# Global attentions of an eight-core hybrid kernel: denominator rounds placed directly behind value rounds, and the short last chunk joined to the sixth value round

## The chip, the cores and the metric

The kernel runs on the 8 cores of one Trainium2 chip. Each core executes the same program on its own data, and no core reads what another has written. The metric is the device time of the slowest core, in microseconds. The median of the kernel before is 2709.31 us.

## The reference

The model takes an image x of shape (2, 64, 56, 56) and applies four layers; between them the image is read as 3136 tokens of 64 channels per batch. Only the two global attentions are touched here. Cut to what matters:

```python
x = x + neighbourhood_attention(_gn(x))
x = triplet_gates(x)
t = _to_tokens(x)
t = t + _L2_attn_ref(_ln_t(t), ...)   # 8 heads of 32: softmax(q k / sqrt(32)) v, then projection and gated feed-forward
t = t + _L2_ffn_ref(_ln_t(t), ...)    # 8 experts, top 2
t = t + _L3_attn_ref(_ln_t(t), ...)   # 8 heads of 8:  softmax(q k / sqrt(8)) v, projection
t = t + _L3_ffn_ref(_ln_t(t), ...)    # 8 experts, top 2
...
attn = jnp.einsum('bhnd,bhmd->bhnm', q, k) * scale
attn = jax.nn.softmax(attn, axis=-1)
out = jnp.einsum('bhnm,bhmd->bhnd', attn, v)
```

## The kernel before

Each core works through the layers one after the other. The function `attention` is called twice. The first call (tiles named `a_`, profile lines 1230 to 1510, head width 32) handles all 3136 queries of one batch in 8 heads of 7 steps, 56 steps of 448 queries. The second call (head width 8) handles 784 queries in 8 heads of 2 steps, 16 steps of 392 queries. In both, the 3136 keys are cut into NCH = 25 chunks of 128, the last of which has only 64 keys. One chunk of one step is a slot `n`; every engine's program is one loop over the slots, written out when the program is built, and a schedule by slot numbers decides what each engine does in which slot.

In a slot TensorE makes

- `scores(n)`, L1340: the transposed scores of one chunk, 128 keys by 448 queries, into psS, a ring of three PSUM banks. ScalarE takes the exponential (L1432) into `prob`, a ring of 16 buffers in SBUF.
- the items of the slot. Either a max item (L1325, for 128 queries against a block of 448 keys into psM; VectorE reduces it, L1462, and sends the negated maximum of each query into a row of the query operand), or a projection (L1312, two matmuls that make queries or keys of the next head; ScalarE copies the upper part, L1410, and VectorE subtracts for the lower part, L1455). There are 175 max items and 14 projections to the 175 slots of a head, so some slots have two items. psM is a ring of three buffers in the first call: item m waits until item m - 3 is done.
- bursts at certain slots. `weigh(g, r)`, L1355, is value round r of step g: four chunks of probabilities times their values, each into 32 partitions of psO, so that the four matmuls of a round use four column tiles of TensorE beside each other. `sum_weights(g, r)`, L1366, does the same with a column block of ones for the denominators: GpSimd first adds the probabilities of two chunks (L1233) into `sums`, a ring of 8, and four pair sums make one denominator round into psD. `last_chunk`, L1376, handles the 25th chunk: 112 queries to each of the four column tiles, for psO and for psD. Each of these float32 matmuls is carried out as two instructions, so that a round counts eight. (The second call has its denominators in the value matmuls and neither `sums` nor psD; APART tells the two apart.)

A step thus has six value rounds (ROUNDS), three denominator rounds (DENS), and one last chunk for each of psO and psD. ScalarE copies psO and psD to SBUF (`out`, L1416), SyncE stores them, and when the seven steps of a head are stored, VectorE finishes the head: it adds the denominators of the four sides (L1478), takes the reciprocal, adds the four sides of the output (L1491) and divides (L1498). These are placed by slot numbers counted from AFTER, which follows from LAST_END, the last slot at which a step's end does something. Each engine takes its instructions strictly in order; TensorE too starts its matmuls in order.

Of the kernel before, what the change touches and what calls it, by code (L numbers as in the profile page):

```python
# [24 lines left out]
NCH = -(-N // P)  # L25
# [1043 lines left out]
SIDES = P // COL  # L1069


def attention(nc, core, name, hd, Tk, Tq, steps, parts, V, part, part_den, den_rec, normed):
# [8 lines left out]
    APART = values_width(hd) == hd  # L1081
# [5 lines left out]
    QW = -(-NQ // QC) * QC  # L1087
    VN = values_width(hd)
    RING, PROBS, LAG = 3, 16, 4
    SUMS, DEN_LAG = 8, 6  # L1090
    O_RING = 3
    ROUNDS, PAIRS = NCH // SIDES, NCH // 2
    DENS = PAIRS // SIDES
    M_BUFS, GB = (3, 1) if APART else (2, 2)
    PIECE = hd * NQ // P
    DP = 112
# [52 lines left out]
    def at(lag):  # L1149
        out = {}  # L1150
        for g in range(STEPS):
            out.setdefault(NCH * g + lag, []).append(g)
        return out
    value_rounds = [at(SIDES * r + SIDES - 1 + LAG) for r in range(ROUNDS)]
    den_rounds = [at(2 * SIDES * r + 2 * SIDES - 1 + DEN_LAG) for r in range(DENS - 1)] if APART else []
    END, DEN_END = NCH - 1 + LAG, NCH + 6
    step_ends, copies = at(END), at(END)
    den_ends, stores = (at(DEN_END), at(DEN_END + 1)) if APART else ({}, at(END + 1))
    LAST_END = DEN_END if APART else END

    AFTER = NCH * steps + LAST_END + 1 - NCH
    T_LOAD, T_DEN, T_REC, T_REC_BACK, T_ADD, T_DIVIDE, T_NORMED = (AFTER + x for x in (1, 12, 13, 20, 15, 29, 30))
# [6 lines left out]
    with ExitStack() as ctx:  # L1169
# [8 lines left out]
        def pb(what, shape):  # L1178
# [3 lines left out]
        s_ready, exp_done, weighed, paired, den_summed, o_copied, d_copied = map(  # L1182
            sem, ("s_ready", "exp_done", "weighed", "paired", "den_summed", "o_copied", "d_copied"))
# [13 lines left out]
        if APART:  # L1197
            sums, D = sb("sums", [P, SUMS, TB]), sb("D", [P, O_RING, TB])
            ones, tail_ones = sb("ones", [P, COL]), sb("tail_ones", [P, COL])
            psD = pb("psD", [P, 512])  # L1200
        psS, psM, psO = pb("psS", [P, RING, 512]), pb("psM", [P, M_BUFS * GB, 512]), pb("psO", [P, 512])
# [16 lines left out]
        def _(pool):  # L1218
# [6 lines left out]
            for g in range(STEPS):  # L1225
                for i in range(PAIRS):
                    k, n = PAIRS * g + i, NCH * g + 2 * i
                    pool.wait_ge(exp_done, n + 2)
                    if k >= SUMS:

                        before, r = divmod(k - SUMS, PAIRS)
                        pool.wait_ge(den_summed, (DENS + 1) * before + r // SIDES + 1)
                    pool.tensor_tensor(sums[:, k % SUMS, :], prob[:, n % PROBS, :], prob[:, (n + 1) % PROBS, :],  # L1233
# [65 lines left out]
        @block.tensor  # L1299
        def _(pe):  # L1300
            def item(m):
                kind, u, what = items[m]
                if m >= M_BUFS:

                    pe.wait_ge(item_done, m - M_BUFS + 1)
                bank = GB * (m % M_BUFS)
                if kind == "project":
                    for i, job in enumerate(what):
                        x, j = jobs[job]
                        src, wd = (Tq, TB) if x == "q" else (Tk, KB)  # L1310
                        for half in range(2):
                            mm = pe.matmul(psM[:, bank + i, 0:wd], parts[:, u, int(x == "k"), half, :],  # L1312
                                           src[:, wd * j:wd * (j + 1)], start=(half == 0), stop=(half == 1))
                        mm.then_inc(projected, 1)
                    return
                if m == first_max[0] and PADS:
                    pe.wait_ge(cleared, PADS)
                if m == first_max[u]:

                    pe.wait_ge(hi_done, NJ * (u + 1))  # L1320
                    pe.wait_ge(item_done, last_project[u] + 1)
                first, end = segments[what[0]]
                for i, (c, kb) in enumerate(what[1]):

                    mm = pe.matmul(psM[0:QC, bank + i, 0:KB], QS[u % 2][SPLIT_ROWS, QC * c:QC * (c + 1)], KS[u % 2][SPLIT_ROWS, KB * kb:KB * (kb + 1)],  # L1325
                                   start=True, stop=True)
                mm.then_inc(max_ready, 1)

            def scores(n):
                g, c = divmod(n, NCH)  # L1330
                u, s = divmod(g, steps)
                if s == 0 and c == 0:

                    pe.wait_ge(hi_done, NJ * (u + 1))
                    pe.wait_ge(item_done, last_project[u] + 1)
                if c == 0:
                    row_wait(pe, g)
                if n >= RING:
                    pe.wait_ge(exp_done, n - RING + 1)
                pe.matmul(psS[:, n % RING, 0:TB], KS[u % 2][:, P * c:P * (c + 1)], QS[u % 2][:, TB * s:TB * (s + 1)],  # L1340
                          start=True, stop=True).then_inc(s_ready, 1)

            def values(g, c):
                first = (g // steps * NCH + c) * VN
                return V[:, first:first + COL]

            def weigh(g, r):

                pe.wait_ge(exp_done, NCH * g + SIDES * (r + 1))
                if r == 0 and g >= 1:  # L1350

                    pe.wait_ge(o_copied, g)
                for i in range(SIDES):
                    c = SIDES * r + i
                    mm = pe.matmul(psO[COL * i:COL * (i + 1), 0:TB], values(g, c), prob[:, (NCH * g + c) % PROBS, :],  # L1355
                                   start=(r == 0), stop=False, skip_group_check=True)
                mm.then_inc(weighed, SIDES)

            def sum_weights(g, r):

                pe.wait_ge(paired, PAIRS * g + SIDES * (r + 1))
                if r == 0 and g >= 1:

                    pe.wait_ge(d_copied, g)
                for i in range(SIDES):
                    mm = pe.matmul(psD[COL * i:COL * (i + 1), 0:TB], ones[:], sums[:, (PAIRS * g + SIDES * r + i) % SUMS, :],  # L1366
                                   start=(r == 0), stop=False, skip_group_check=True)
                mm.then_inc(den_summed, 1)

            def last_chunk(g, ps, w):  # L1370

                c, wd = NCH - 1, TB // SIDES
                pe.wait_ge(exp_done, NCH * (g + 1))
                for i in range(SIDES):
                    q = slice(wd * i, wd * (i + 1))
                    mm = pe.matmul(ps[COL * i:COL * (i + 1), q], w, prob[:, (NCH * g + c) % PROBS, q],  # L1376
                                   start=False, stop=True, skip_group_check=True)
                return mm
            for m in items_at(-1):
                item(m)  # L1380
            pe.wait_ge(cleared, len(clears))
            for n in range(SLOTS + LAST_END + 1 - NCH):
                if n < SLOTS:
                    scores(n)
                    for m in items_at(n):
                        item(m)
                for r in range(ROUNDS):
                    for g in value_rounds[r].get(n, ()):
                        weigh(g, r)
                for r, rounds in enumerate(den_rounds):  # L1390
                    for g in rounds.get(n, ()):
                        sum_weights(g, r)
                for g in step_ends.get(n, ()):
                    last_chunk(g, psO, values(g, NCH - 1)).then_inc(weighed, 1)
                for g in den_ends.get(n, ()):
                    sum_weights(g, DENS - 1)
                    last_chunk(g, psD, tail_ones[:]).then_inc(den_summed, 1)

        @block.scalar
        def _(act):  # L1400
# [17 lines left out]
            for m in items_at(-1):  # L1418
                take_upper(m)
            for n in range(SLOTS + LAST_END + 1 - NCH):  # L1420
                if n < SLOTS:
                    act.wait_ge(s_ready, n + 1)
                    if n >= PROBS:

                        act.wait_ge(weighed, n - PROBS + 1)
                        if APART:
                            g, c = divmod(n - PROBS, NCH)
                            if c < NCH - 1:
                                act.wait_ge(paired, PAIRS * g + c // 2 + 1)
                            else:  # L1430
                                act.wait_ge(den_summed, (DENS + 1) * (g + 1))
                    act.activation(prob[:, n % PROBS, :], psS[:, n % RING, 0:TB], ACT.Exp, scale=scale).then_inc(exp_done, 1)  # L1432
                    for m in items_at(n):
                        take_upper(m)
                for g in copies.get(n, ()):
                    act.wait_ge(weighed, NCH * (g + 1))
                    out(g, psO, O, o_copied)
                for g in den_ends.get(n, ()):
                    act.wait_ge(den_summed, (DENS + 1) * (g + 1))
                    out(g, psD, D, d_copied)  # L1440

# [676 lines left out]
```

## Time and profile before

| | |
|---|---|
| median of two runs | 2709.31 us (2706.95 to 2711.67) |
| the profiled execution | 2708.68 us, span of its slowest core 2706.9 us |
| spans of the eight cores | 2688.2 to 2706.9 us |
| TensorE matmuls, busy | 2343.4 us, 87% |
| VectorE, busy | 1743.2 us, 64% |
| ScalarE, busy | 1483.3 us, 55% |
| GpSimd, busy | 877.5 us, 32% |

Busy time is summed over all stages of the program. The first global attention occupies the stretch from about 716 to 1941 us, the second one from about 2330 to 2640 us. The start of a matmul tells more than its duration, since matmuls overlap and a duration contains the latency.

### The profile page before, as it was taken

Reading aid. Unit: us, or ns where it says so; the run is one execution under the profiler, and the core shown is the slowest. Engines: PE = TensorE matmul, PEld = TensorE weight load, DVE = VectorE, ACT = ScalarE, POOL = GpSimd, SP = SyncE. Lnnn points to the kernel's source line nnn. Section 1 sums busy time; section 2 is a strip of 40 time slices with the busy share of each in tenths; the row PEclk is TensorE's granted clock in tenths of the full one; section 3 lists DMA queues with packets and bytes.
Section 4 is the critical chain, followed back from the end, with each engine's and each line's share of the span. In section 5 each row is a group of like instructions: output and inputs, shape, how many; then the busy total and the mean of one; then the engine's idle time right before and its main releaser. Section 6 shows DMA issues by size and latency. Waiting matters only on the chain. (4 is left out here: it accounts for less than half of the span.)

```text
span 2706.9 us, 47108 instructions; the slowest of 8 cores (2688.2 to 2706.9 us)
## 1 busy us (share of the span) xinstructions
PE 2343.4 (87%) x16365; PEld 1377.9 (51%) x16365; DVE 1743.2 (64%) x4106; ACT 1483.3 (55%) x3217; POOL 877.5 (32%) x807
## 2 busy tenths in 40 slices
PE   3688888846999999999999999999676996999994
PEld 2577777625555454545455454554245554555542
DVE  5566666553777877787777878677234543888752
ACT  4377767612466666666666666666412542466661
POOL 1100010000566666666666666666400000100000
PEclk9798889855799999999999999999876995899995
DMA  4110101023001001010100101010113002000001
GB/s 148 52 41 35 44 34 42 14 35 65 4 12 37 23 12 48 12 48 12 43 17 12 48 14 50 12 43 18 49 53 65 1 1 59 4 18 15 13 18 28
DMA packets 97831, 87.61 MB, mean 32 GB/s; under 512 B 65176, under 2 KB 87674, under 8 KB 96034
## 3 DMA queue, kind: packets, MB, share of 16 engines
q1 hardware_dynamic: 97594, 84.59, 11.2%
q8 instruction: 132, 2.16, 0.3%
q14 instruction: 105, 0.86, 0.1%
HBM read 46.35 MB, written 26.63 MB: 27 GB/s over the span
## 5 line engine op out<-in xcount | busy, mean ns | idle before, releaser
L1432 ACT ACTIVATE a_prob<-a_psS 128x448 f32<-128x448 f32 (+1 forms) x1800 | 873.4, 535 | 556.3 <-PE a_psS L1340 544.8
L1462 DVE TENSOR_REDUCE a_part_max<-a_psM 128x1 f32<-128x448 f32 (+1 forms) x1600 | 1004.8, 673 | 262.2 <-PE a_psM L1325 256.0
L1233 POOL TENSOR_TENSOR a_sums<-a_prob 128x448 f32<-128x448 f32 x672 | 764.3, 1143 | 478.2 <-ACT a_prob L1432 474.9
L1340 PE MATMUL a_psS<-a_QS,a_KS 128*128 128x448 f32 (+1 forms) x1800 | 703.8, 404 | 14.6 <-DMA a_QS<-a_neg 9.1
L1325 PE MATMUL a_psM<-a_KS,a_QS 96*128 96x448 f32 (+1 forms) x1792 | 645.7, 390 | 20.1 <-DVE a_part_max L1462 13.6
L1340 PEld LDWEIGHTS a_psS<-a_QS,a_KS 128*128 128x128 f32 x1800 | 335.4, 189 | 453.5 <-ACT a_prob L1432 381.4
L1355 PE MATMUL a_psO<-a_prob,a_V 128*32 128x448 f32 (+1 forms) x3456 | 406.4, 542 | 0.0
L1325 PEld LDWEIGHTS a_psM<-a_KS,a_QS 96*128 96x128 f32 (+1 forms) x1792 | 337.0, 191 | 103.1 <-DVE a_part_max L1462 72.0
L511 ACT ACTIVATE na_S<-na_S,na_low 112x280 f32<-112x280 f32 x448 | 224.5, 524 | 130.9 <-DVE na_low L543 129.0
L434 PE MATMUL na_psS<-na_KS,na_QS 128*112 128x280 f32 x448 | 183.5, 411 | 70.3 <-DMA na_KS<-scratch_na_qk 70.1
L445 PE MATMUL na_psT<-ident,na_S 112*100 112x112 f32 (+1 forms) x1344 | 224.0, 283 | 10.0 <-ACT na_probT L499 8.4
L445 PEld LDWEIGHTS na_psT<-ident,na_S 112*100 112x100 f32 (+1 forms) x1344 | 158.6, 135 | 24.7 <-issue 12.4
L1366 PE MATMUL a_psD<-a_sums,a_ones 128*32 128x448 f32 x1344 | 161.1, 551 | 0.0
L434 PEld LDWEIGHTS na_psS<-na_KS,na_QS 128*112 128x112 f32 x448 | 88.6, 198 | 92.8 <-DMA na_KS<-scratch_na_qk 73.8
L964 POOL MEMSET m_Taug<- 1x3136 f32 (+1 forms) x2 | 3.4, 1724 | 399.5 <-POOLq L95 399.5
L543 DVE CUSTOM_DVE_ANT_0 na_S<-na_psS,T 112x280 f32<-112x280 f32 x224 | 96.5, 445 | 51.9 <-issue 51.1
L1355 PEld LDWEIGHTS a_psO<-a_prob,a_V 128*32 128x32 f32 x3456 | 68.1, 108 | 120.8 <-issue 83.5
L543 DVE CUSTOM_DVE_ANT_0 na_S<-na_psS,R 112x280 f32<-112x280 f32 x224 | 96.6, 444 | 41.8 <-issue 40.8
L1895 DVE TENSOR_TENSOR m_hidden<-m_gelu,m_pw 128x392 f32<-128x392 f32 x136 | 70.7, 559 | 65.6 <-PE m_pw L1784 54.7
L1455 DVE TENSOR_TENSOR a_KS<-a_psM,a_KS 32x448 fp32r<-32x448 f32 x112 | 67.8, 616 | 68.0 <-ACT a_KS L1410 67.2
L1831 ACT ACTIVATE m_gelu<-m_pu,m_b1s 128x392 f32<-128x392 f32 x136 | 73.2, 584 | 69.6 <-PE m_pu L1777 69.4
L499 ACT ACTIVATE na_probT<-na_psT 100x336 f32<-100x336 f32 x252 | 109.5, 434 | 0.6 <-PE na_psT L445 0.6
(273 smaller groups left out, 2135.8 us busy)
## 6 DMA issues: line engine op xcount, KB each, us to landing
scratch_a_part<-a_O SPq DMA_DIRECT2D x56, 224.0 KB
a_sides<-scratch_a_part SPq DMA_DIRECT2D x8, 1568.0 KB, 7.7
scratch_na_qk<-np_parts SPq DMA_DIRECT2D x14, 448.0 KB, 2.7
na_QS<-scratch_na_qk SPq DMA_DIRECT2D x32, 196.0 KB
na_KS<-scratch_na_qk SPq DMA_DIRECT2D x32, 196.0 KB
scratch_a_den<-a_D SPq DMA_DIRECT2D x224, 1.8 KB
a_QS<-a_neg SPq DMA_DIRECT2D x200, 0.5 KB, 2.0
a_rec<-scratch_a_rec SPq DMA_DIRECT2D x8, 392.0 KB
```

The costliest lines, as they stand in the source:

```text
L434: pe.matmul(psS[0:QT, s % BANKS, 0:KT], QS[b][:, QT * t:QT * t + QT], k[:, FIRST_Y[ty]:FIRST_Y[ty] + KY, FIRST_X[tx]:FIRST_X[tx] + KX], st ...
L445: mm = pe.transpose(psT[0:KX * r, s % BANKS, QT * n:QT * n + QT], S[:, s % RING, VR * n:VR * n + KX * r], core.ident[0:QT, 0:QT])
L499: return act.activation(out, in_, ACT.Copy)
L511: act.activation(S[:, s % RING, :], S[:, s % RING, :], ACT.Exp, scale=-1.0, bias=low[:, s % RING:s % RING + 1]).then_inc(exp_done, 1)
L543: dve.tensor_tensor_reduce(S[:, s % RING, :], psS[0:QT, s % BANKS, 0:KT], bias[hp % 2][:, place_of(*divmod(t, TILES_X)), :], 1.0, 3.0e38, ...
L1233: pool.tensor_tensor(sums[:, k % SUMS, :], prob[:, n % PROBS, :], prob[:, (n + 1) % PROBS, :], ALU.add).then_inc(paired, 1)
L1325: mm = pe.matmul(psM[0:QC, bank + i, 0:KB], QS[u % 2][SPLIT_ROWS, QC * c:QC * (c + 1)], KS[u % 2][SPLIT_ROWS, KB * kb:KB * (kb + 1)], star ...
L1340: pe.matmul(psS[:, n % RING, 0:TB], KS[u % 2][:, P * c:P * (c + 1)], QS[u % 2][:, TB * s:TB * (s + 1)], start=True, stop=True).then_inc(s_ ...
L1355: mm = pe.matmul(psO[COL * i:COL * (i + 1), 0:TB], values(g, c), prob[:, (NCH * g + c) % PROBS, :], start=(r == 0), stop=False, skip_group ...
L1366: mm = pe.matmul(psD[COL * i:COL * (i + 1), 0:TB], ones[:], sums[:, (PAIRS * g + SIDES * r + i) % SUMS, :], start=(r == 0), stop=False, sk ...
L1432: act.activation(prob[:, n % PROBS, :], psS[:, n % RING, 0:TB], ACT.Exp, scale=scale).then_inc(exp_done, 1)
L1462: dve.tensor_reduce(part_max[0:QC, seg[0] % 2, at:at + len(pairs)], psM[0:QC, bank:bank + len(pairs), 0:KB], AX.X, ALU.max).then_inc(item_ ...
```

## The change

Before, the denominator rounds have slots of their own (13 and 21 behind the step's begin, and 31 for the third with the last chunk of psD), the sixth value round stands at slot 27 and the last chunk of psO at slot 28. After, the value rounds stand at slots 7, 11, 15, 19, 23 and 28; the last chunk of psO follows directly on the sixth round; denominator rounds 0, 1 and 2 follow directly on value rounds 2, 4 and 5 (DEN_BURSTS), and the last chunk of psD directly on the third denominator round. O is copied at slot 28 as before, D at 29 instead of 31, and both are stored from slot 30 on (32 before; 29 before in the second call). LAST_END becomes 29 (31 before in the first call, 28 in the second), and with it the slots of a head's finishing move. The instructions themselves stay the same.

```diff
-    SUMS, DEN_LAG = 8, 6
+    SUMS = 8
...
+    DEN_BURSTS = [min(2 * r + 2, ROUNDS - 1) for r in range(DENS)]
...
-    value_rounds = [at(SIDES * r + SIDES - 1 + LAG) for r in range(ROUNDS)]
-    den_rounds = [at(2 * SIDES * r + 2 * SIDES - 1 + DEN_LAG) for r in range(DENS - 1)] if APART else []
-    END, DEN_END = NCH - 1 + LAG, NCH + 6
-    step_ends, copies = at(END), at(END)
-    den_ends, stores = (at(DEN_END), at(DEN_END + 1)) if APART else ({}, at(END + 1))
-    LAST_END = DEN_END if APART else END
+    END = NCH - 1 + LAG
+    bursts = [at(SIDES * r + SIDES - 1 + LAG) for r in range(ROUNDS - 1)] + [at(END)]
+    o_copies, d_copies, stores = at(END), at(END + 1) if APART else {}, at(END + 2)
+    LAST_END = END + 1
...
-                for r in range(ROUNDS):
-                    for g in value_rounds[r].get(n, ()):
+                for r, burst in enumerate(bursts):
+                    for g in burst.get(n, ()):
                         weigh(g, r)
-                for r, rounds in enumerate(den_rounds):
-                    for g in rounds.get(n, ()):
-                        sum_weights(g, r)
-                for g in step_ends.get(n, ()):
-                    last_chunk(g, psO, values(g, NCH - 1)).then_inc(weighed, 1)
-                for g in den_ends.get(n, ()):
-                    sum_weights(g, DENS - 1)
-                    last_chunk(g, psD, tail_ones[:]).then_inc(den_summed, 1)
+                        if r == ROUNDS - 1:
+                            last_chunk(g, psO, values(g, NCH - 1)).then_inc(weighed, 1)
+                        if APART and r in DEN_BURSTS:
+                            sum_weights(g, DEN_BURSTS.index(r))
+                        if APART and r == ROUNDS - 1:
+                            last_chunk(g, psD, tail_ones[:]).then_inc(den_summed, 1)
...
-                for g in copies.get(n, ()):
+                for g in o_copies.get(n, ()):
                     act.wait_ge(weighed, NCH * (g + 1))
                     out(g, psO, O, o_copied)
-                for g in den_ends.get(n, ()):
+                for g in d_copies.get(n, ()):
                     act.wait_ge(den_summed, (DENS + 1) * (g + 1))
                     out(g, psD, D, d_copied)
```

## Rows read from the trace of the kernel before

**Rows 1.** Windows, core 6, 1000 to 1800 us: busy us of PE, PEld, DVE, ACT, POOL; clock

```profile
1000.00:1800.00 800.00, 791.85 (x5123) 401.13 (x5123) 600.23 (x1050) 504.02 (x1045) 491.65 (x433) 1.00 0.09 27
```

**Rows 2.** Waits, 1000 to 1200 us: total us, times, longest

```profile
PEld a_psM L1325 <- DVE a_part_max L1462: 7.5, 20, 1.5
```

**Rows 3.** Order of time of PE around a lone value round: start us, us, what

```profile
1301.84 0.37 PE L1340 MATMUL a_psS<-a_QS,a_KS 128*128 128x448 f32 x1
1302.05 0.37 PE L1325 MATMUL a_psM<-a_KS,a_QS 96*128 96x448 f32 x1
1302.35 0.96 PE L1355 MATMUL a_psO<-a_prob,a_V 128*32 128x448 f32 x8
1303.24 0.47 PE L1340 MATMUL a_psS<-a_QS,a_KS 128*128 128x448 f32 x1
1303.55 0.37 PE L1325 MATMUL a_psM<-a_KS,a_QS 96*128 96x448 f32 x1
```

**Rows 4.** Order of time around the last chunks of psO and of psD

```profile
1310.61 0.36 PE L1325 MATMUL a_psM<-a_KS,a_QS 96*128 96x448 f32 x1
1310.90 0.40 PE L1376 MATMUL a_psO<-a_prob,a_V 128*32 128x112 f32 x8
...
1311.01 0.63 DVE L1462 TENSOR_REDUCE a_part_max<-a_psM 128x1 f32<-128x448 f32 x1 [0.46 <-PE a_psM L1325]
...
1311.23 0.47 PE L1340 MATMUL a_psS<-a_QS,a_KS 128*128 128x448 f32 x1
...
1312.65 0.96 PE L1366 MATMUL a_psD<-a_sums,a_ones 128*32 128x448 f32 x8
1313.43 0.37 PE L1376 MATMUL a_psD<-a_prob,a_tail_ones 128*32 128x112 f32 x8
1313.73 0.47 PE L1340 MATMUL a_psS<-a_QS,a_KS 128*128 128x448 f32 x1
```

**Rows 5.** Order of time of PE at the end of the last step

```profile
1938.65 0.96 PE L1355 MATMUL a_psO<-a_prob,a_V 128*32 128x448 f32 x8
1939.42 0.38 PE L1376 MATMUL a_psO<-a_prob,a_V 128*32 128x112 f32 x8
1939.62 0.94 PE L1366 MATMUL a_psD<-a_sums,a_ones 128*32 128x448 f32 x8
1940.37 0.38 PE L1376 MATMUL a_psD<-a_prob,a_tail_ones 128*32 128x112 f32 x8
```

**Rows 6.** Groups by line and form, 1000 to 1200 us: busy us, mean ns, idle before

```profile
L1340 PE MATMUL a_psS<-a_QS,a_KS 128*128 128x448 f32 x225 | 92.0, 409 | 0.0
...
L1491 DVE TENSOR_TENSOR a_whole<-a_whole,a_sides 128x784 f32<-128x784 f32 x3 | 4.2, 1389 | 0.0
L1491 DVE TENSOR_TENSOR a_whole<-a_sides 128x784 f32<-128x784 f32 x2 | 3.8, 1900 | 0.1
...
L1478 DVE TENSOR_TENSOR a_den<-a_den 112x28 f32<-112x28 f32 x6 | 2.8, 459 | 0.1
L1498 DVE TENSOR_TENSOR a_whole<-a_whole,a_rec 128x784 f32<-128x784 f32 x1 | 1.7, 1686 | 0.0
```

**Rows 7.** Order of time around a projection with no burst behind it

```profile
1262.68 0.56 PE L1312 MATMUL a_psM<-a_Tk,a_parts 128*128 128x448 f32 x2
...
1263.88 0.62 DVE L1455 TENSOR_TENSOR a_QS<-a_psM,a_QS 32x448 fp32r<-32x448 f32 x1 [1.56 <-ACT a_QS L1410]
...
1264.56 0.47 PE L1325 MATMUL a_psM<-a_KS,a_QS 96*128 96x448 f32 x1 [0.49 <-DVE a_QS L1455]
```

**Rows 8.** Order of time behind the first side's add of a finished head

```profile
1196.56 1.67 DVE L1462 TENSOR_REDUCE a_part_max<-a_psM 128x1 f32<-128x448 f32 x3
1197.22 0.47 PE L1325 MATMUL a_psM<-a_KS,a_QS 96*128 96x448 f32 x1 [1.16 <-DVE a_part_max L1462]
```

**Rows 9.** Order of time at slot 23 of a step

```profile
1306.19 0.96 PE L1355 MATMUL a_psO<-a_prob,a_V 128*32 128x448 f32 x8
...
1306.73 1.14 POOL L1233 TENSOR_TENSOR a_sums<-a_prob 128x448 f32<-128x448 f32 x1 [0.78 <-ACT a_prob L1432]
```

## The prediction

> **What bounds the kernel now.** I read the view by windows first, then the chain of waits, then the order of time of TensorE alone. The eight cores run the same program on their own data and meet nowhere, so one core is enough. Over 800 us in the middle of the first global attention TensorE is busy 791.85 us at a granted clock of 1.00, its 2.4 GHz level, VectorE 600 us, ScalarE 504 us, GpSimd 492 us [rows 1]. So TensorE sets the pace of this stage; its 56 steps take a good 1200 of 2707 us, 9 of them 200 us [rows 6], some 22 us each. The waits agree: TensorE's weight loads of max matmuls wait for VectorE's maxima only 7.5 us in 200 [rows 2]. The reader is to look next at when each matmul starts, since a matmul's own duration contains its latency.
>
> **What a burst costs.** In the plain rhythm of a slot a score matmul is followed after 0.21 us by a max matmul (1301.84 to 1302.05), and that after 0.21 us by the next score: 0.42 us a slot. A value round stands 0.30 us behind its max matmul instead of 0.21, the next score comes 0.89 us after its start, and the max matmul behind that after 0.31 instead of 0.21 [rows 3]. So a lone round costs 0.30 + 0.89 + 0.31 - 0.42 = 1.08 us. The last chunk alone (eight matmuls of 112 columns) costs 0.29 + 0.33 + 0.31 - 0.42 = 0.51 us, and as the tail of the third denominator round 0.30 us from its start to the next score [rows 4]. What a round costs when another follows directly is in the trace too: in the very last step, where no scores are left, the sixth value round, the last chunk, the third denominator round and its last chunk stand back to back, 0.77, 0.20 and 0.75 us from start to start, across psO and psD [rows 5]. That is exactly the new sixth burst. So every entry and exit of column-tile work costs about 0.09 + 0.12 + 0.10 = 0.31 us beside its columns.
>
> **The sum on TensorE.** By the code there are ten places per step at which a burst stands between scores: six value rounds, the last chunk, two denominator rounds, and the third denominator round with its last chunk (counting the last two apart gives the eleven of the description). Before: 8 x 1.08 + 0.51 + (0.30 + 0.77 + 0.30 + 0.31 - 0.42 = 1.26) = 10.41 us a step. After: three lone value rounds 3.24, two value rounds with a denominator round 2 x (1.08 + 0.77) = 3.70, and the last burst 0.30 + 0.77 + 0.20 + 0.75 + 0.30 + 0.31 - 0.42 = 2.21, together 9.15. That is 1.26 us a step, 70.6 us over 56 steps. Two corrections: the last three steps have no max matmuls or few, and there ScalarE is close behind TensorE; the very last step's end is joined already: minus 1.6. The second global attention (16 steps, no denominator rounds) only joins the last chunk to the sixth value round, 16 x 0.31 = 5 us; VectorE reduces two blocks at once there and is about as busy as TensorE lets it, so I take 3 (between 0 and 5). No instruction is added or removed.
>
> **What the bursts were good for.** The psM ring has three buffers: a max matmul waits until VectorE has reduced the one three items back. Reductions that stand behind each other start 0.53 us apart ((1.67 - 0.62)/2, the three reductions in [rows 8]), and TensorE makes one each 0.42 us. So between bursts VectorE falls behind and in each burst it catches up. A clean run of five slots just fits: a reduction begins 0.40 us after its matmul's start (1310.61 to 1311.01 in [rows 4]) and the matmul that takes its buffer can start 0.66 us after that (1196.56 to 1197.22 in [rows 8]), 1.06 in all against 1.25 for three slots, and the lag grows by 0.11 an item. A lone value round gives back four slots' lag. So the rounds' regular rhythm alone costs nothing. What doesn't fit is extra work in front of the reductions, and before the change a burst was never more than three slots off for most of it. Bursts stand now after slots 2, 3, 6, 7, 11, 13, 15, 19, 21, 23 of 25, and after the change after 3, 7, 11, 15, 19, 23. Two kinds of such work:
>
> (a) Projections of the next head, 14 a head. Such an item goes to ScalarE and then to VectorE before its buffer is free: started at 1262.68, subtraction at 1263.88, and the max matmul three items on started only at 1264.56, 0.66 us late [rows 7]. This happens where no burst stands between a projection and the third item after it. From the item schedule written out for a head: now at 1 of its 14 projections (step 3, slot 24, the one in the rows), after the change at 6 (slots 12, 50, 70, 79, 99 and 137 of 175). A projection in the middle of a run finds ScalarE a little later, some 0.1 us (my estimate: its exponentials stand behind each other there), but has a slot more of room where it is alone in its slot: about 0.55 us for three of the new ones, 0.66 + 0.12 to 0.22 for the two that share their slot with a max item, and 0.2 more for the old one, now two slots further from a burst: 3.4 us a head.
>
> (b) The finishing of the previous head on VectorE: three denominator adds of 0.46, a short reciprocal, the first side 1.90, two more sides 1.4 each, the division 1.69 us [rows 6]. Now one of them shows on TensorE: the 1.90 us add stands ahead of the reductions that begin at 1196.56, and the max matmul starts at 1197.22, 1.16 us of idle time ahead of it, 1.3 us late by the rhythm [rows 8]. These are moved two slots earlier, since the end of a step is (slot 29 of the step's count, not 31): to slots 17, 20, 24, 28 and 34 behind the step's begin. I walked slots 16 to 40 with the durations above: the denominators at 17 delay the reduction that max matmul 21 needs by 0.74 beyond the one burst at 19, and its two followers by 0.12 each; the first side at 20 lies under the long burst at 23 but for 0.2; the second side at 24 falls into the only run of five slots, together with a projection at slot 25, so that max matmul 28 is 1.5 late; the third side at 28 lies wholly under the new 2.21 us burst; the division at 34 costs 0.43 and 0.24. Sum 3.4 against 1.3 now, of which 0.55 is the projection counted in (a): 1.6 more.
>
> So VectorE takes back 3.4 + 1.6 = 5.0 us of the 8.8 (7 x 1.26) that a head gains, over seven heads some 35 us. Its bounds: nothing, if VectorE's extra work finds room that my walk doesn't see, and 8.8 a head, if every short lag is carried over into the following lone rounds.
>
> Here a rule of the Trainium skill speaks against the change. The page TensorEngine Tiling (Array Packing), Performance Considerations, PSUM Bottleneck, says that packing makes TensorE faster but not the emptying of PSUM, which may become the bottleneck then. The trace agrees in the small: a reduction each 0.53 us against a matmul each 0.42 us. Carried to the end it would be rival C below.
>
> **Moved steps and their queues.** A denominator round is now queued behind a value round, with scores behind both. Rounds 1 and 2 go two slots later, which only frees the sum buffers later: the pair sum that reuses them (slots 17 and later) needs scores that are not out yet, so GpSimd doesn't meet it. The third goes three slots earlier and needs the sum of chunks 22 and 23. That one starts now at 1306.73 and takes 1.14, so it ends 1.68 us after the burst of slot 23 begins (1306.19) [rows 9]; the new round comes 1.85 + 5 x 0.42 + 0.1 + 0.77 + 0.20 = 5.0 us after that. Margin 3.3 us: free. On ScalarE the copy of O waits inside the last burst, about 1.1 us in, and lies under the remaining 1.1 us; the copy of D comes a slot later, behind one exponential; scores may be three ahead, so both are hidden (if not, up to 0.5 us a step). The sixth value round is a slot later; the exponential that reuses its buffers is eight slots on. SyncE's stores come two slots earlier (one later in the second attention) and wait for nothing new.
>
> **The sum.** 70.6 - 1.6 + 3 - 35 = 37 us. The profiled execution took 2708.68 us for a span of 2706.9, and the median is 2709.31, so the same difference is taken off the median: 2672 us, 1.4% less.
>
> **Rivals.**
> A, the forecast: VectorE takes back 3 to 7 us a head: 2658 to 2687 us. For it: both kinds of stall can be seen today wherever no burst is near. Against: my 0.55 is half an estimate. Chance 0.50.
> B, the bursts' saving comes nearly whole: less than 3 us a head is lost, down to nothing: 2636 to 2658. For it: VectorE has 25% idle time, and a stall of one item takes away the next. Chance 0.28.
> C, VectorE's pace takes the place of the switches (the skill's rule in full): over 7 us a head is lost, 2687 to 2712. For it: three of six bursts are lone ones that give back only some 0.5 us. Against: TensorE would have to wait over 1.2 us a step, and its weight loads wait 0.8 today, a part of it hidden [rows 2]. Chance 0.18.
> D, slower: the third denominator round waits for GpSimd, and scores, maxima and everything behind them on TensorE with it. It costs nothing up to a lag of 3.3 us of the pair sums; to come out 2% slower than before it would have to eat 37 + 54 = 91 us, 1.6 us a step, so a lag of 4.9 us, four sums in the queue. GpSimd is busy 61% and would be 64%, and starts each sum at once today. 2763 us, chance 0.02.
> E, the bursts don't join: a switch from psO to psD, or of weights, drains TensorE as a switch to full tiles does. 2700 to 2712. Against: the 0.20 us from psO's last chunk to psD's round [rows 5]. Chance 0.02.
>
> **Chances and range.** Two per cent, about what a measurement of this kernel can tell from no change, is 54 us: 2655 and 2763. Below 2655 lies nearly all of B and a little of A: 0.30. Above 2763: 0.02. The rest 0.68. The range leaves out the outer part of C and the very edge of B: 2637 to 2697.
>
> **What the changed profile should show.** In the order of time of TensorE: six bursts a step, of eight, eight, sixteen, eight, sixteen and thirty-two matmuls; 0.77 between a value round's start and the denominator's; 9.15 us a step for bursts. In the waits: those of max matmuls on a_part_max and on a_QS or a_KS up from 7.5 us in 200 to about 14; a step near 21.6 us on average, with the longest where a head is finished. Wrong would make it: a denominator round that waits for a_sums, a score that waits for ScalarE behind the copies, or a granted clock below 1.00 in this stage.

## The result and the profile after

The changed kernel takes 2687.98 us (median of 11 runs) against 2710.95 (10 runs); the ratio of the runs is 0.9918, 95% interval [0.9905, 0.9931]. That is 23 us or 0.8% less; 2672 was forecast, and the measured time lies inside the stated range of 2637 to 2697. (Of most kernels here, the one before included, some executions are 2 to 7% longer, with a lower clock on one die or both; the medians count them, ratios and readings leave them out.) The profiled execution has a span of 2689.0 us, 17.9 less than before.

First the order of time of TensorE, core 5 of the changed kernel: a lone value round, one with a denominator round, and the end of a step.

```profile
1302.30 0.36 PE L1324 MATMUL a_psM<-a_KS,a_QS 96*128 96x448 f32 x1
1302.59 0.96 PE L1354 MATMUL a_psO<-a_prob,a_V 128*32 128x448 f32 x8
1303.48 0.47 PE L1339 MATMUL a_psS<-a_QS,a_KS 128*128 128x448 f32 x1
...
1308.55 0.96 PE L1354 MATMUL a_psO<-a_prob,a_V 128*32 128x448 f32 x8
1309.32 0.94 PE L1365 MATMUL a_psD<-a_sums,a_ones 128*32 128x448 f32 x8
1310.19 0.47 PE L1339 MATMUL a_psS<-a_QS,a_KS 128*128 128x448 f32 x1
...
1319.28 0.96 PE L1354 MATMUL a_psO<-a_prob,a_V 128*32 128x448 f32 x8
1320.05 0.38 PE L1375 MATMUL a_psO<-a_prob,a_V 128*32 128x112 f32 x8
1320.24 0.94 PE L1365 MATMUL a_psD<-a_sums,a_ones 128*32 128x448 f32 x8
1320.99 0.38 PE L1375 MATMUL a_psD<-a_prob,a_tail_ones 128*32 128x112 f32 x8
1321.30 0.47 PE L1339 MATMUL a_psS<-a_QS,a_KS 128*128 128x448 f32 x1
```

The lone round costs what it cost in [rows 3] (0.29 and 0.89), the joined ones start 0.77 behind each other, and the end of a step has the distances of [rows 5]: 0.77, 0.19, 0.75. Each burst costs what the sum says; only the score behind a joined denominator round comes 0.87 us after the round's start and not 0.89. But the windows show that TensorE is no longer busy all the time. Columns as in [rows 1].

```profile
1000.00:1800.00 800.00, 775.08 (x5186) 423.37 (x5182) 592.36 (x1070) 505.99 (x1056) 500.63 (x439) 1.00 0.10 30
```

791.85 us before, 775.08 now: the matmuls now leave 25 of 800 us open instead of 8. The waits of 1000 to 1200 us name VectorE (total us, times, longest):

```profile
PEld a_psM L1324 <- DVE a_part_max L1459: 13.0, 39, 1.2
...
ACT a_O L1413 <- PE a_psO L1375: 9.7, 9, 1.9
...
PEld a_psM L1311 <- DVE a_part_max L1459: 4.2, 5, 1.7
PEld a_psM L1324 <- DVE a_KS L1452: 3.0, 4, 0.9
...
PEld a_psM L1324 <- DVE a_QS L1452: 2.2, 3, 0.9
```

The first was 7.5 us, 20 times [rows 2]. The three lines of max matmuls (L1324) are 18.2 us together, where about 14 were forecast, and a step of a full head takes 21.9 us on average, where 21.6 were. The line of ScalarE is the wait for the last burst before O is copied, 1.1 us a step; O is copied while the denominator round still runs. The weight loads of the denominator rounds wait 0.2 us in all for GpSimd (groups of the same stretch; busy us, mean ns, idle before):

```profile
L1365 PEld LDWEIGHTS a_psD<-a_sums,a_ones 128*32 128x32 f32 x216 | 6.7, 110 | 8.9 <-issue 8.6 <-POOL a_sums L1232 0.2
```

**Where the time went.** I took two sums from the order of time of each kernel. One is the duration of a head: seven steps, from one last chunk of psD to the next seventh. The other is what TensorE waits in a head: every distance between two starts beyond the rhythm's (0.21 us, 0.30 ahead of a round, 0.31 behind one), added up. I take every matmul's start by itself for this, since two max matmuls behind each other can stand in one row. The two largest waits of the changed kernel are in every head, the first at the projection of slot 21:

```profile
1333.20 0.36 PE L1324 MATMUL a_psM<-a_KS,a_QS 96*128 96x448 f32 x1
...
1333.22 2.24 POOL L1232 TENSOR_TENSOR a_sums<-a_prob 128x448 f32<-128x448 f32 x2 [1.79 <-ACT a_prob L1429]
1333.45 2.28 DVE L1475 TENSOR_TENSOR a_den<-a_den 112x28 f32<-112x28 f32 x3
...
1334.91 0.37 PE L1339 MATMUL a_psS<-a_QS,a_KS 128*128 128x448 f32 x1
1335.77 0.33 DVE L1477 RECIPROCAL a_den<-a_den 112x28 f32<-112x28 f32 x1
...
1336.01 1.62 DVE L1459 TENSOR_REDUCE a_part_max<-a_psM 128x1 f32<-128x448 f32 x3
...
1336.63 0.68 PE L1311 MATMUL a_psM<-a_Tk,a_parts 128*128 128x448 f32 x2 [1.35 <-DVE a_part_max L1459]
```

VectorE adds denominators for 2.28 us, the reductions behind them start at 1336.01, and the projection, due at 1335.12, starts at 1336.63, 1.5 us late. The next is 1.0 us at slot 28, behind the second side at slot 24, and a third of 0.57 us at slot 37, behind the division (1.28 us) at slot 34:

```profile
1350.79 1.28 DVE L1495 TENSOR_TENSOR a_whole<-a_whole,a_rec 128x784 f32<-128x784 f32 x1
...
1351.88 0.37 PE L1324 MATMUL a_psM<-a_KS,a_QS 96*128 96x448 f32 x1
...
1352.66 0.47 PE L1324 MATMUL a_psM<-a_KS,a_QS 96*128 96x448 f32 x1 [0.41 <-DVE a_part_max L1459]
```

A projection with no burst behind it looks as in [rows 7]:

```profile
1327.08 0.56 PE L1311 MATMUL a_psM<-a_Tk,a_parts 128*128 128x448 f32 x2
...
1328.28 0.62 DVE L1452 TENSOR_TENSOR a_KS<-a_psM,a_KS 32x448 fp32r<-32x448 f32 x1 [1.31 <-ACT a_KS L1407]
...
1328.95 0.47 PE L1324 MATMUL a_psM<-a_KS,a_QS 96*128 96x448 f32 x1 [0.48 <-DVE a_KS L1452]
1329.27 0.37 PE L1339 MATMUL a_psS<-a_QS,a_KS 128*128 128x448 f32 x1
```

Note the last line: behind a max matmul that came late the score starts 0.32 us later, not 0.21. A late matmul costs its lateness and 0.1 us more.

The ledger, in us a head (medians of six heads of the profiled core; a long wait is one over 0.12 us; the last column is the head without its waits). e2 and e4 are left out, since there the heads differ among themselves.

| kernel | bursts a step | head | waits | of it long | short | rest |
|---|---|---|---|---|---|---|
| before | 10 | 155.5 | 4.3 | 2.1 | 2.2 | 151.1 |
| e10 before, placed | 10 | 153.1 | 2.0 | 0.3 | 1.7 | 151.1 |
| e6 before, half maxima | 10 | 151.8 | 0.8 | 0.6 | 0.1 | 151.1 |
| e9 end joined | 8 | 154.5 | 7.9 | 4.7 | 3.2 | 146.5 |
| changed | 6 | 153.1 | 11.1 | 6.4 | 4.7 | 142.0 |
| e1 finishing back | 6 | 151.7 | 9.7 | 5.2 | 4.5 | 142.0 |
| e8 short sums | 6 | 151.2 | 9.2 | 4.5 | 4.7 | 142.0 |
| e3 projections moved | 6 | 150.0 | 8.0 | 3.3 | 4.7 | 142.0 |
| e7 changed, half maxima | 6 | 147.7 | 5.7 | 4.9 | 0.8 | 142.0 |
| e5 both, placed again | 6 | 147.2 | 5.2 | 0.9 | 4.3 | 142.0 |

The rest depends on the number of bursts alone: 151.1, 146.5 and 142.0. The long waits go with the placing of VectorE's extra work. The short ones do not: they stay at 4.3 to 4.7 in e1, e3, e5 and e8, and fall to 0.8 only where the reductions themselves are shorter (e7).

### The profile page after: what moved, and what is told of

Read it like the earlier page. It is cut to its first block and busy times, and to the rows that moved or that the text cites. A ratio compares the mean times of both kernels' runs of the same rounds, so it can differ in the third digit from the quotient of the medians.

```text
span 2689.0 us, 47108 instructions; the slowest of 8 cores (2664.8 to 2689.0 us)
## 1 busy us (share of the span) xinstructions
PE 2297.6 (85%) x16365; PEld 1404.5 (52%) x16365; DVE 1716.6 (64%) x4106; ACT 1476.4 (55%) x3217; POOL 878.2 (33%) x807
## 5 line engine op out<-in xcount | busy, mean ns | idle before, releaser
L1459 DVE TENSOR_REDUCE a_part_max<-a_psM 128x1 f32<-128x448 f32 (+1 forms) x1600 | 988.2, 672 | 262.5 <-PE a_psM L1324 258.5
L1429 ACT ACTIVATE a_prob<-a_psS 128x448 f32<-128x448 f32 (+1 forms) x1800 | 864.4, 537 | 504.5 <-PE a_psS L1339 492.4
L1339 PE MATMUL a_psS<-a_QS,a_KS 128*128 128x448 f32 (+1 forms) x1800 | 680.3, 392 | 15.9 <-DMA a_QS<-a_neg 8.7
L1324 PE MATMUL a_psM<-a_KS,a_QS 96*128 96x448 f32 (+1 forms) x1792 | 664.0, 400 | 34.0 <-DVE a_part_max L1459 17.2
L1324 PEld LDWEIGHTS a_psM<-a_KS,a_QS 96*128 96x128 f32 (+1 forms) x1792 | 337.9, 191 | 165.4 <-DVE a_part_max L1459 106.8
L1311 PE MATMUL a_psM<-a_Tk,a_parts 128*128 128x448 f32 x336 | 100.5, 394 | 20.8 <-PEq L95 11.0
```

Of the source, the lines that this page charges most:

```text
L1459: dve.tensor_reduce(part_max[0:QC, seg[0] % 2, at:at + len(pairs)], psM[0:QC, bank:bank + len(pairs), 0:KB], AX.X, ALU.max).then_inc(item_ ...
```

## The experiments

**e1, the finishing of a head back in its old slots.**

```diff
-    AFTER = NCH * steps + LAST_END + 1 - NCH
+    AFTER = NCH * steps + LAST_END + 1 - NCH + (2 if APART else 0)
```

> The changed kernel, with one thing undone: the slots at which VectorE finishes a head in the first global attention (denominators, three side adds, division) stand where they stood before, two slots later. Theory (VectorE's extra work, where no burst covers it, takes the saving back): the two large stalls behind slots 17 and 24, 1.5 and 1.0 us a head in the trace, become smaller because each of the five operations now has a burst within two slots: 1.5 us a head less, about 2678 us. Rival 1 (the finishing costs nothing beyond what it did before, the loss is elsewhere): 2688. Rival 2 (the rounds' rhythm itself costs, whatever stands between): 2688.

Measured: 2681.62 us, ratio 0.9882 [0.9859, 0.9905]; a head 151.7, 1.4 less than with the whole change. The 1.5 at slot 21 is gone, the 1.0 at 28 and the 0.57 at 37 too; 0.7 appears at slot 23 and 1.2 at 39, behind the division. So the two slots by which LAST_END moved the finishing cost 1.4 us a head, as expected.

**e2, the finishing at the long bursts.**

```diff
-    ADD_SLOTS = 4
+    if APART:
+        T_LOAD, T_DEN, T_REC, T_REC_BACK, T_DIVIDE, T_NORMED = (AFTER + x for x in (1, 10, 11, 18, 43, 44))
+    ADD_AT = [AFTER + x for x in (18, 23, 35)] if APART else ...
...
```

> The changed kernel, with the finishing of a head placed at the long bursts: denominators at slot 15, the three side adds at 23, 28 and 40, the division at 48. Theory: both large stalls go, 2.5 us a head over seven heads, 17 us: about 2671. If VectorE's contention with GpSimd makes the operations longer wherever they stand, only the place counts, and it is still about 2671. Rival (the loss is not in the finishing): 2688.

Measured: 2693.64 us, ratio 0.9914 [0.9885, 0.9943]: nothing gained. My edit was at fault: the denominators, now two slots earlier, come before their transfer has landed, and VectorE waits with the reductions behind it. Over all eight cores (48 heads) 34 heads take 150.1 to 151.3 us, the others 152.3 to 156.0. The short ones are 1.8 to 3.0 us below the 153.1 of the changed kernel, where the theory wanted 2.5; so the time speaks for nothing, but these heads speak for the theory.

**e3, projections moved** by one or two items where no burst covers them (for e3 to e5):

```diff
+        for m in range(LEAD, len(items) - 8):
+            if items[m][0] == "project" and not any(n % NCH in BURSTS for n in range(slot_of[m], slot_of[m + 3])):
+                items[m], items[m + 1] = items[m + 1], items[m]
```

> The changed kernel, with the 6 of 14 projections of a head that have no burst between them and the third item behind them moved one or two items later, so that one is there. Theory: the stalls at max matmuls three items behind a projection go, 0.64 + 0.14 + 0.36 + 0.44 + 0.45 + 0.65 + 0.13 + 0.40 = 3.2 us a head in the trace, less what comes back as small lags: 20 us over seven heads, about 2668. Rival (the chain over ScalarE isn't what holds TensorE; it is the rhythm): 2688.

Measured: 2667.3 and 2666.9 us (two readings, so no interval); a head 150.0 us, 3.1 less than in the changed kernel. The waits behind projections are gone but for 0.2 us a head, and the waits of the finishing stand as they were. The theory holds for the long waits. The rival (the rhythm) is not their cause; the short ones, which stay at 4.7, are of its kind.

**e4, e2 and e3 together.**

> The moved projections and the finishing at the long bursts together. Theory: both savings add up, 37 us: about 2651, which is the full 70 us of the switches less some 10 us of small lags. Rival (the two share one cause, VectorE's total load, and a stall removed at one place comes back at another): 2665 to 2675.

Measured: 2683.4 to 2689.3 us, ratio 0.9906 [0.9883, 0.9928]: neither the theory's 2651 nor the rival's 2665 to 2675. The same fault as in e2, and it shows something of its own. The order of time of VectorE, and the windows around the wait:

```profile
1326.08 1.53 DVE L1483 TENSOR_TENSOR a_den<-a_den 112x28 f32<-112x28 f32 x3 [2.99 <-DMA a_den<-scratch_a_den]
```

```profile
1300.00:1320.00 20.00, 20.00 (x139) 11.02 (x139) 14.52 (x28) 12.55 (x27) 13.24 (x12) 1.00 0.12 26
1320.00:1330.00 10.00, 6.52 (x40) 3.11 (x38) 6.80 (x14) 3.90 (x9) 4.73 (x5) 0.91 0.47 144
1330.00:1350.00 20.00, 20.00 (x123) 11.06 (x119) 14.83 (x25) 12.56 (x26) 10.04 (x9) 0.87 0.11 33
...
1328.50:1334.00 5.50, 5.50 (x18) 3.31 (x18) 2.49 (x5) 1.99 (x4) 1.03 (x1) 0.50 0.29 75
1337.00:1400.00 63.00, 62.78 (x426) 34.34 (x424) 50.07 (x87) 42.36 (x88) 40.23 (x36) 1.00 0.06 19
```

VectorE stands 2.99 us before its transfer, and a max matmul starts 3.6 us late, at 1328.50. The granted clock, 1.00 ahead of it (the 2.4 GHz level), is 0.50 (the 1.2 GHz level) from 1328.5 to 1334 and 1.00 again from 1337 on; the 0.87 is the mean of 20 us that hold both. At 0.50 a max matmul follows its score after 0.37 us instead of 0.21. So a wait this long costs more than itself here.

**e5, placed again**, on top of e3: denominators at slot 23, adds at 28, 40 and 48, division at 53.

```diff
-    ADD_SLOTS = 4
+    if APART:
+        T_LOAD, T_DEN, T_REC, T_REC_BACK, T_DIVIDE, T_NORMED = (AFTER + x for x in (1, 18, 19, 26, 48, 49))
+    ADD_AT = [AFTER + x for x in (23, 35, 43)] if APART else ...
...
```

> The moved projections, and the finishing of a head placed once more: denominators at slot 23, side adds at 28, 40 and 48, the division at 53, each ahead of a burst of 1.85 or 2.2 us and the denominators late enough for their transfer to be there. Theory: of the 7.1 us a head by which TensorE still waits with the projections moved alone, the 1.5 behind slot 17 and the 1.0 behind slot 24 go, and the clock stays at 1.00: a head takes 147.6 us instead of 150.0, about 2650 us. Rival (any finishing work costs what it takes, wherever it stands, since VectorE's lag is carried on): 150 us a head, 2667.

Measured: 2646.26 us, ratio 0.9767 [0.9748, 0.9786]: the fastest that leaves nothing out, 2.3% below the kernel before. A head takes 147.2, of which 0.9 is long waits. TensorE over 1000 to 1800 us:

```profile
1000.00:1800.00 800.00, 797.30 (x5398) 441.72 (x5396) 619.57 (x1115) 527.25 (x1099) 514.76 (x457) 1.00 0.11 31
```

**e6 and e7, maxima over half a block**, in the kernel before and in the changed one. These leave half of each maximum out; TensorE's work stays the same.

```diff
-                dve.tensor_reduce(..., psM[0:QC, bank:bank + len(pairs), 0:KB],
+                dve.tensor_reduce(..., psM[0:QC, bank:bank + len(pairs), 0:KB // 2],
```

> The kernel before, with each maximum taken over half of its block (224 of 448 columns; the outputs are those of a wrong maximum): VectorE's reductions become some 0.23 us shorter and no longer fall behind TensorE, whose work stays the same. Theory: a head loses the 2 us that it waits on VectorE, 153.3 instead of 155.5: 2693. Rival (those waits are not VectorE's): 2710.

> The changed kernel with the same halved reductions. Theory: the switches alone remain between this and the one before it, 7 x 1.26 = 8.8 us a head and 70 us in all, since VectorE has room everywhere: some 144.5 us a head, 2623 us; the stalls behind projections stay in part, as their chain over ScalarE is not shorter (up to 3 us a head, then 2640). Rival (a burst costs less when it stands alone than I take it to, the saving was never there): the distance stays at 23 us, 2670.

Measured: e6 2657.58 us, ratio 0.9814 [0.9794, 0.9833]; e7 2625.57 us, 0.9686 [0.9669, 0.9703]. A reduction takes 390 ns:

```profile
L1462 DVE TENSOR_REDUCE a_part_max<-a_psM 128x1 f32<-128x224 f32 x233 | 87.5, 390 | 70.9 <-PE a_psM L1325 68.7
```

e6 gained 50 us by its ratio, where 17 were expected. From the first score to the last chunk the first attention went from 1230.2 to 1204.9 us, and the second, whose reductions take two blocks each, from 310.6 to 292.5: that one was bound by VectorE to a good part, which I hadn't reckoned. The stretch between the two was some 7 us shorter as well (medians over the cores 386.6 and 379.5), which the edit doesn't touch; why is open. In the first attention, a head lost 3.6 us, all its waits but 0.8, where I had counted 2. Between e6 and e7 the second attention hardly changes (292.5 to 291.6) and the first goes to 1169.5, 35 us less. The rest of a head falls by 9.1 us (151.1 to 142.0) where 8.8 were reckoned, and 4.9 of it go to waits. The waits that stay in e7, 5.7 a head, are those behind the projections (3.0 to 3.2: their chain over ScalarE is no shorter), those at slots 21 and 28 (1.7), and 0.8 of short ones. So neither outcome for the distance of the two medians came true, 70 or 23 us; it was 32.

**e8, short pair sums**, 56 of 448 columns on GpSimd; the kernel leaves the rest of each sum out.

```diff
-                    pool.tensor_tensor(sums[:, k % SUMS, :], prob[:, n % PROBS, :], prob[:, (n + 1) % PROBS, :],
+                    pool.tensor_tensor(sums[:, k % SUMS, 0:56], prob[:, n % PROBS, 0:56], prob[:, (n + 1) % PROBS, 0:56],
```

> The changed kernel with GpSimd's pair sums made over 56 of 448 columns (the denominators are wrong), so that GpSimd runs an eighth or so of the time. Theory: VectorE's adds of two operands from SBUF are long only where a pair sum runs beside them: the three denominator adds go from 0.74 to about 0.19 us each, the other adds to 0.97; with that the stall of 1.5 us behind slot 17 nearly goes, a head takes 151.5 instead of 153.1 us: 2677. Rival (their length is their own): 153.1 a head, 2688.

Measured: 2677.09 us, ratio 0.9876 [0.9857, 0.9896]; a head 151.2. VectorE's groups over one head's finishing (1310 to 1346 us):

```profile
L1488 DVE TENSOR_TENSOR a_whole<-a_sides 128x784 f32<-128x784 f32 x1 | 1.0, 967 | 0.0
...
L1475 DVE TENSOR_TENSOR a_den<-a_den 112x28 f32<-112x28 f32 x3 | 0.5, 183 | 0.1
```

The adds take 183 ns instead of the 0.76 us each in the head shown above (0.96, 1.07 and 0.19), and the wait at slot 21 is gone. Their length was the neighbour's doing.

**e9, only the end of the step joined**; denominator rounds 0 and 1 in slots 13 and 21.

```diff
+    DEN_BURSTS = [None, None, ROUNDS - 1]
...
+    den_rounds = [at(2 * SIDES * r + 2 * SIDES - 1 + 6) for r in range(DENS - 1)] if APART else []
```

> Half of the change: the last burst of a step is joined as in the changed kernel (sixth value round, last chunk, third denominator round and its last chunk at slot 28), while denominator rounds 0 and 1 keep their own slots, 13 and 21. Eight bursts a step. Theory: 0.65 of the 1.26 us a step are saved, 4.5 us a head, and TensorE waits less than in the changed kernel, since bursts stand closer: the stalls of the projections at slots 12 and 20 don't come, that behind slot 17 is smaller. About 153 us a head, the same as for the whole change, and about 2688 us. Rival (each join is worth its share of the measured gain, 2.35 us a head for four): 154.3 us a head, 2699.

Measured: 2702.03 us, ratio 0.9949 [0.9926, 0.9971]; a head 154.5. The rival's number came out, not mine. The ledger shows why: the rest fell to 146.5, 4.6 below the kernel before, where I had 4.5, but waits are 7.9. The projection waits at slots 12, 70 and 137 do stay away. Those of the finishing are all there: 1.5 at slot 21, since the projection stands ahead of the burst in its slot and not behind it, 1.0 at 28 and 0.6 at 37. So the agreement with equal shares comes from a full half of the switches, all of the finishing's new waits and few of the projections'; I take it for a coincidence.

**e10, the placing alone on the kernel before.**

```diff
+        BURSTS = {2, 3, 6, 7, 11, 13, 15, 19, 21, 23}
...
-    ADD_SLOTS = 4
+    if APART:
+        T_LOAD, T_DEN, T_REC, T_REC_BACK, T_DIVIDE, T_NORMED = (AFTER + x for x in (1, 14, 15, 22, 45, 46))
+    ADD_AT = [AFTER + x for x in (20, 24, 37)] if APART else ...
...
```

> The kernel before with its ten bursts, but with the placing alone: the one uncovered projection moved, and the finishing of a head put ahead of pairs of neighbouring bursts (denominators at slot 21, side adds at 27, 31 and 44, the division at 52). Theory: this takes away the 1.3 and the 0.65 us by which TensorE waits now, some 2.4 us a head: 153.0 instead of 155.5, about 2693 us, so that most of what the changed kernel gains with the placing (147.2 a head) is the join's. Rival (the placing is the gain, whatever the bursts are): below 150 us a head.

Measured: 2695.07 us, ratio 0.9931 [0.9904, 0.9958]; a head 153.1, as expected. With placing on both sides the join is worth 153.1 - 147.2 = 5.9 us a head; without, 2.4 (155.5 - 153.1).

## Why the prediction was right, and which steps were off

- **TensorE is the bound of the stage, and a switch costs 0.31 us.** Shown: 9.1 us a head (151.1 to 142.0) between the kernels, between e6 and e7, and between e10 and e5; 8.8 was the sum. The 0.3 between them is the score that follows a joined denominator round after 0.87 us, where the sum had 0.89. The price read from the last step of the old trace [rows 5] came out at every place where it was used.
- **VectorE takes a part of it back.** Shown by e3, e5, e7 and e10. Predicted 5.0 us a head, measured 6.8 (4.3 to 11.1). Its parts:
  - projections: 3.4 predicted, 2.5 found (3.3 against 0.8). The six places are the six predicted (slots 12, 50, 70, 79, 99, 137), with 0.64, 0.36, 0.44, 0.45, 0.65 and 0.40 us at the matmul held back.
  - finishing: 1.6 predicted, 1.8 found (3.1 against 1.3), but partly by luck, since the terms differ. I had the denominators at 0.46 us each; two of the three now start beside a pair sum of GpSimd and take 0.96 and 1.07, and that made 1.5 us of the wait put at 0.74 (e8). And I had put the second side (slot 24) together with the projection of slot 50: I counted them in the same step, while the finishing runs in the first step of the next head. Alone it costs 1.0, not 1.5. The division costs 0.57, near the 0.67 of the walk.
  - left out: "the rounds' regular rhythm alone costs nothing" is the step that failed. The short waits grew from 2.2 to 4.7 us a head, 2.5 more, as much as the projections. They stand in the last slots of a run without a burst: slots 1 to 3 of a step (from 1.7 to 2.3 us a head) and 13 to 15 (from 0.4 to 1.7). The 0.1 us that TensorE loses behind each late matmul is among them; I had seen the 0.31 behind the late matmul of [rows 7] and not counted it. Placing leaves them at 4.3 (e5), reductions of 0.39 us bring them to 0.8 (e7): these are VectorE's pace.
- **The last steps and the second attention.** I took 1.6 off and put 3 on. The second attention gained about what I had: its median over the eight cores is 310.6 us before and 307.4 after, though the cores of one kernel differ by 3 us. The last seven steps of the first attention, by the starts of their scores, take 144.7 us before and 144.2 after, 0.5 less, where the terms of my sum give some 5.6 (8.8 - 1.6 - 1.6). The two steps in which the maxima run out are slower than before (17.7 to 17.9 and 18.9 to 19.3). Scores wait for exponentials there, and I take it that a 2.2 us burst leaves ScalarE without work; that was only argued, no run separates it.
- **The sum.** The first attention went from 1230.2 to 1212.0 us, 18.2 less where I had 34. Over a head it is 2.4 us less where I had 3.8, which makes 10 us of the difference in seven heads; the last steps make the other 5. Medians moved by 23, predicted 37.
- **Rivals.** The result is A's mechanism at its border to C: VectorE takes back 6.8 of 9.1, where A had 3 to 7, and the median of 2688 stands at the edge of A's range of 2658 to 2687. B is out for this kernel, D and E too (no wait of a denominator round on a_sums over 0.2 us; 0.77 from psO to psD). The Trainium skill, page TensorEngine Tiling (Array Packing), PSUM Bottleneck, says that emptying PSUM may become the bottleneck. The trace agrees with it in part, for some 75% of a head's gain went this way. But of the 6.8 us, 4.3 are long waits, a matter of place: e5 takes the long ones down to 0.9, and there VectorE's busy share rises from 74% to 77% and TensorE is busy 797 of 800 us. Only the 2.5 us of short waits are a matter of VectorE's rate.

## What to carry to other kernels

Joining bursts that need another tile shape saves a switch each, and what it costs can be read where the old kernel already has two of them back to back. But a burst is also the time in which the engine that empties PSUM catches up; before moving bursts together, list what else that engine does, and place each such piece directly ahead of a burst, late enough for its transfers. Here the join was worth 0.8% without that. With placing on both sides it was worth about 1.7% (0.9767 against 0.9931, each to the kernel before); the placing alone was worth 0.7%. And look for short waits at the end of each run between bursts: placing doesn't remove them.

## What the runs showed of the hardware

- An add of two SBUF operands on VectorE that starts while a GpSimd add is running is longer by nearly what is left of that one. In the changed kernel the adds of 112 x 28 elements at 1333.45 and 1334.44 take 0.96 and 1.07 us, and end 0.05 us after the pair sums that had begun 0.23 and 0.12 us before them. The third, with no sum beside it, takes 0.19, as in e8 (0.18). An add of 128 x 784 elements takes 1.90 [rows 6] beside a sum begun just before it (0.07 us before the one at 1194.73) and 0.97 without. Where it begins 0.28 us ahead of the sum (1341.62) it takes 0.98, and the sum 1.68 instead of 1.14. A reduction out of PSUM takes 0.61 to 0.62 us either way. The Trainium skill, page SBUF — State Buffer, Who interferes with whom, says that a VectorE instruction with two SBUF inputs contends with a GpSimd one that reads SBUF, and that the order of issue decides which one waits; the trace agrees.
- The clock fell from 1.00 to 0.50 for 5 to 8 us behind a wait in which TensorE was busy 0.06 of 3.5 us (e4, 1325.0 to 1328.5), and stayed at 1.00 with the waits of up to 1.5 us of the changed kernel.
- A max matmul that waits for its buffer has its successor start 0.31 to 0.32 us after it, one that doesn't 0.21.
